# Layer-0 expert blocks: the copy of each block's first weight moves from ScalarE to VectorE

**Profiler page.** The page is one execution under the profiler, slowest core; times in us unless marked ns, Lnnn a source line. Parts: engine busy times, 40 slices in busy tenths (PEclk is TensorE's granted clock), DMA queues, the critical chain, the costliest instruction groups (busy, mean ns, idle before and its releaser), DMA issues.

```text
span 692.7 us, 19629 instructions
## 1 busy us (share of the span) xinstructions
PE 623.7 (90%) x6221; PEld 440.0 (64%) x6222; DVE 470.5 (68%) x1228; ACT 436.2 (63%) x1218; POOL 442.8 (64%) x652
## 2 busy tenths in 40 slices
PE   4788988888988898996899999998999999999993
PEld 3667767678877775773344555556999855555442
DVE  5678785645554518997579888885444488787884
ACT  2565433476776655776665687775444387878893
POOL 7675888889058899982122487843333168878782
PEclk9999999999999999998799999999999999999997
DMA  8995111135667621110010010101222101111110
GB/s 254 285 314 142 42 46 54 48 102 133 104 121 142 130 53 32 31 32 1 1 33 2 13 36 32 36 22 30 69 68 68 55 25 40 34 32 33 33 47 16
DMA packets 69466, 48.34 MB, mean 70 GB/s; under 512 B 8011, under 2 KB 63750, under 8 KB 69382
## 3 DMA queue, kind: packets, MB, share of 16 engines
q1 hardware_dynamic: 62332, 34.09, 18.9%
q0 software_dynamic: 6144, 12.63, 7.4%
q10 hardware_dynamic: 906, 0.55, 0.3%
HBM read 24.00 MB, written 23.24 MB: 68 GB/s over the span
## 4 chain that ended last, share of the span: by engine, by line
PE 52%; DVE 16%; POOL 12%; issue 9%; ACT 6%; DMA 4%; SPq 0%; ACTq 0%; DVEq 0%; POOLq 0%
PE bank L1759 12%; PE bank L1012 7%; PE bank L1739 5%; PE bank L1839 5%; PE bank L1830 5%; POOL yg_first L1056 4%; ACT pb L1904 4%; DVE nmx L2071 3%; DMA xg<-x_half 3%; POOL spacer L1051 2%; PE bank L579 2%; PE bank L1116 2%; PE bank L1126 1%; DVE turns L1398 1%; POOL pool_xy L365 1%
## 5 line engine op out<-in xcount | busy, mean ns | idle before, releaser
L1904 ACT ACTIVATE pb<-bank,nmx 128x512 f32<-128x512 f32 x256 | 173.4, 690 | 65.2 <-DVE nmx L2071 65.0
L2071 DVE TENSOR_REDUCE nmx<-bank 128x2 f32<-128x1024 f32 x128 | 155.1, 1216 | 15.7 <-PE bank L1759 14.7
L1671 POOL TENSOR_TENSOR vs<-vt_first,rz 128x256 f32<-128x256 f32 x64 | 39.3, 615 | 62.1 <-DVE rz L2047 61.5
L1739 PEld LDWEIGHTS bank<-pb,vs 128*32 128x32 f32 x2048 | 54.1, 110 | 37.4 <-issue 22.2
L1739 PE MATMUL bank<-pb,vs 128*32 128x128 f32 x2048 | 68.9, 275 | 2.0 <-POOL vs L1671 2.0
L382 POOL DMA_INDIRECT x_half<-pool_xy,slot x64 | 62.0, 969 | 10.6 <-issue 10.6
L1759 PE MATMUL bank<-qk 64*128 64x512 f32 x256 | 65.6, 622 | 1.6 <-ACT pb L1904 1.5
L1759 PE MATMUL bank<-qk_first 64*128 64x512 f32 x256 | 65.9, 633 | 1.2 <-ACT qk_first L1297 0.7
L1245 ACT ACTIVATE turns<-bank,cols 128x128 f32<-128x128 f32 x148 | 46.2, 363 | 31.1 <-PE bank L1116 29.6
L1671 POOL TENSOR_TENSOR vs<-vt,rz 128x256 f32<-128x256 f32 x64 | 39.2, 615 | 39.1 <-DVE rz L2047 34.9
L1704 POOL COPY xn_all<-w 128x512 f32 x39 | 23.9, 613 | 46.4 <-PE bank L1830 46.4
(11 more groups left out here) (275 smaller groups left out, 1466.8 us busy)
## 6 DMA issues: line engine op xcount, KB each, us to landing
y_half<-ys SPq DMA_DIRECT2D x74, 64.5 KB
x_half<-zero SPq DMA_DIRECT2D x2, 2368.0 KB, 17.1
xg<-x_half SPq DMA_DIRECT2D x74, 64.0 KB
x_sorted<-zero SPq DMA_DIRECT2D x1, 2496.0 KB, 18.9
xn_all<-x_sorted SPq DMA_DIRECT2D x39, 64.0 KB, 1.8
y_sorted<-xn_all SPq DMA_DIRECT2D x39, 64.0 KB, 1.6
x_all<-in_L_attn_x_dram SPq DMA_DIRECT2D x8, 256.0 KB, 5.6
w<-in_L_ffn_W_dram SPq DMA_DIRECT2D x1, 2048.0 KB, 11.0
```

Source lines behind the costliest of these rows:

```text
L1671: pool.tensor_tensor(vs[s][:, :, :], vt[bt % 2][:, n // 2 % TT, :, :].rearrange("p j d -> p (j d)") .unsqueeze(1).broadcast_to([P, 2, D]), ...
L1739: mm = pe.matmul(bank[c * 2 * VD:(c + 1) * 2 * VD, at:at + P], vs[k % SLOTS][:, ab, c * 2 * VD:(c + 1) * 2 * VD], pb[k % SLOTS * 2 + ab][: ...
L1904: act.activation(pb[s + ab][:, :], psum[score_banks(k) + ab], ACT.Exp, bias=nmx[:, s + ab:s + ab + 1], scale=1.0, accum_out=zz[:, s + ab:s ...
L2071: dve.tensor_reduce(nmx[:, s:s + 2], banks[:, score_banks(k):score_banks(k) + 2, :], AX.X, ALU.max, negate=True).then_inc(n_mx, 1)
```

**Timings so far.**

| what | value |
| --- | --- |
| profiled execution, its own time | 694.37 us |
| its span | 692.7 us |
| PE busy | 623.7 us (90%) |
| VectorE busy | 470.5 us (68%) |
| ScalarE busy | 436.2 us (63%) |
| GpSimd busy | 442.8 us (64%) |
| chain that ended last | PE 52%, DVE 16%, POOL 12%, issue 9%, ACT 6%, DMA 4% |

**Computes.**

```python
def _moe(xn, gate_w, gate_b, ew1, eb1, ew2, eb2):       # E = 6, K = 2, D = 128, H = 256
    logits = xn @ gate_w + gate_b
    tw, ti = jax.lax.top_k(logits, K)
    tw = jax.nn.softmax(tw, axis=-1)
    w_full = jnp.sum(tw[..., None] * jax.nn.one_hot(ti, E, dtype=tw.dtype), axis=-2)
    h = jax.nn.gelu(jnp.einsum('bsd,edh->besh', xn, ew1) + eb1[None, :, None, :], approximate=False)
    eo = jnp.einsum('besh,ehd->besd', h, ew2) + eb2[None, :, None, :]
    return jnp.einsum('bse,besd->bsd', w_full, eo)
...
x = x + s * silu(ffn(xn))      # then the same form for layer 1
```

**Patch.** The copy of the first weight is taken out of ScalarE's program and put into VectorE's: copy 0 ahead of the loop, copy i+1 between the store of the transposed rows of block i and the bias addition of block i-3. VectorE reads an expert's number earlier than it did. Waits on `o_up` that a later wait of VectorE implies are left out for the later blocks. ScalarE no longer waits there for the weights' loading and preparation (`ld_w`, `wb_ok`).

```diff
@@ ScalarE
             expert = expert_reader(act, mybir.EngineType.Activation)
-            act.wait_ge(ld_w, N_LD)
-            act.wait_ge(wb_ok, 2)
-
-            def copy_weight(k):
-                e = expert(k)
-                if k >= NW:
-                    act.wait_ge(o_up, k - NW + 1)
-                act.activation(wst0[k % NW][:, :], w_e1[:, bass.ds(e, 1), :].rearrange("p a h -> p (a h)"),
-                               ACT.Copy).then_inc(o_w, 1)
-
-            copy_weight(0)
-            copy_weight(1)
-            expert(2)
             for k in range(NB0):
                 e = expert(k)
-                if k + 2 < NB0:
-                    copy_weight(k + 2)
-                expert(k + 3)
+                expert(k + 1)
                 act.wait_ge(o_up, k + 1)
@@ VectorE
+            def copy_weight(k):
+                e = expert(k)
+                if NW <= k <= LEAD + 1:
+                    dve.wait_ge(o_up, k - NW + 1)
+                dve.tensor_copy(wst0[k % NW][:, :], w_e1[:, bass.ds(e, 1), :].rearrange("p a h -> p (a h)")).then_inc(o_w, 1)
+
             def store_turned(k):
                 dve.wait_ge(o_T, k + 1)
-                if k > 1:
+                if 1 < k <= LEAD:
                     dve.wait_ge(o_up, k - 1)
@@
+            copy_weight(0)
             for i in range(NB0 + LEAD):
-                expert(max(i - LEAD + 2, 0))
+                expert(i + 2)
                 if i < NB0:
                     store_turned(i)
+                if i + 1 < NB0:
+                    copy_weight(i + 1)
                 if i >= LEAD:
                     finish_block(i - LEAD)
```

**Estimate beforehand.** TensorE's transpose and four matmuls, plus 16.5 us waiting for rows, were taken to fill the blocks. Only the start's gain counted: 694.5 - 1.0 = 693.5 us, range 690.5 to 696.5 us, 0.90 chance of within 1%.

**Outcome.** The kernel now needs 0.84% more time.

| | kernel before | changed kernel |
| --- | --- | --- |
| median of the runs made together, 14 of each | 697.14 us | 701.76 us |
| ratio to the kernel before, 95% interval | | 1.0084 [1.0066, 1.0102] |
| profiled execution, its own time | 694.37 us | 701.6 us |
| its span | 692.7 us | 699.9 us |
| ScalarE busy | 436.2 us | 414.1 us |

The kernel is 0.8% slower, outside the range of the forecast. The last line takes the start of the first and of the 74th transpose from the timeline (138.91 and 238.54 us before, 139.41 and 244.06 us after). This stretch, all but the last steps of the blocks, holds 5.0 of the 7.2 us by which the two profiled spans differ; 0.5 us is there before it, and the rest after it. The medians differ by 4.6 us; the other 2.6 of the 7.2 are scatter, as the profiled execution of the kernel before lies 2.8 us under its median and that of the changed kernel at its own.

The account below looks back on a forecast made before the run.

Parts of the forecast that it names:

- The copy is about 0.22 us and hidden in VectorE's turn: VectorE's block turn: copy of 256 elements about 0.22 us, done about 1.1 us in, before the second product ends at about 1.5 us.
- The way to a slower kernel: 0.1 us in each block, about 702 us: VectorE's copy doesn't fit ahead of the addition; 74 x 0.1 = 7.4 us; chance of slower by over 1%: 0.05.
- ScalarE and VectorE have slack, and taking 31 us off ScalarE is worth nothing by itself: Steady blocks: ScalarE waits 29 us, VectorE 28 us; 74 x 0.415 = 31 us off ScalarE counts nothing, as TensorE doesn't wait for it.
- The start gains 1 us, as the Gelu table can be loaded earlier: Start of blocks: without ScalarE's three copies the table load begins about 1.3 us earlier; about 1 us gained, most reaching the end.

**Why the prediction was wrong.**

The change moved 74 copies of 128 x 256 fp32 elements, tile to tile, from ScalarE to VectorE. The kernel became 0.84% slower (ratio 1.0084 [1.0066, 1.0102], 701.76 against 697.14 us), where 1 us of gain was forecast.

**The main cause.** One of the 74 copies took 4.94 us in place of 0.28, and that stall is nearly the whole loss. It began 0.14 us after GpSimd had begun four back-to-back additions of 4.92 us in all, from tile to tile, and ended 0.16 us after them. VectorE's next operations, a bias addition and the store of a transpose, began only as it ended, at 174.16 and 174.36 us. TensorE, which needed that store, stood still for 3.9 us and then ran about 3 us at the granted clock 0.50, the level of 1.2 GHz. Eight blocks around it took 15.15 us in place of 9.79. With a semaphore wait between the four additions, so that a held copy gets in at the next gap, and all 74 copies still on VectorE, the ratio to the kernel before was 0.9999 [0.9964, 1.0034]. With the nine copies near the additions put back on ScalarE it was 1.0017 [0.9990, 1.0043]. With those nine alone moved to VectorE in the kernel before it was 1.0072 [1.0042, 1.0101].

It is the form of the copy that GpSimd's work holds up. Written as a reduction over an axis of one element, the same move of data took 0.41 us in each of 74 calls, also beside the four additions, and the kernel took 694.68 us, ratio 0.9928 [0.9902, 0.9955]. The Trainium skill, page "SBUF — State Buffer", section "Who interferes with whom", says that VectorE and GpSimd share a pair of ports, held whole by whoever starts first; that a copy or `tensor_scalar` in a two-port mode takes it, and that `tensor_reduce` does not on this chip. The traces agree on which form is held: copies for up to 4.94 us, the reduction never (at most 0.420 us). On how long, the measurement is what counts. Behind four GpSimd additions without a wait between them the copy got in after none of the first three, and during GpSimd's indirect DMAs a copy was held in the middle of the instruction alone (numbers in the last section).

Point by point:

- *The copy is about 0.22 us and hidden in VectorE's turn.* Undisturbed it took 0.283 us (the mean of the 19 copies from 175.7 to 201 us, when GpSimd was idle; each is 0.28 in the timeline), and there it was hidden. The estimate took about half of the 0.416 us of a copy of 512 elements; from the two measured times I estimate that some 0.15 us of a copy did not shrink with its size. That miss was small. The step that failed is that the copy was taken to be hidden in every turn: the prediction priced the copy alone and asked only what stands behind it on VectorE, not what GpSimd does at the time. The sum over the 74 copies was 31.6 us, where 74 x 0.283 is 20.9. Of the 10.7 us more, 4.7 are the one stall; the rest is in copies of up to 0.79 us beside GpSimd's indirect DMAs and memsets, and outside the eight blocks the pace did not suffer from them by more than 0.4 us.
- *The way to a slower kernel: 0.1 us in each block, about 702 us.* The time it named was hit (701.76 us) by coincidence, as another mechanism made it. It did name GpSimd's work, but as a stretch of all blocks. The pace up to block 20 and from block 28 on was that of before, within 0.7 and 0.4 us, and with nine copies moved the loss was already whole.
- *ScalarE and VectorE have slack, and taking 31 us off ScalarE is worth nothing by itself.* This held. ScalarE's busy time fell by 22 us (not by 31, as the record of a copy overlaps that of the Gelu before it by about 0.1 us), and its waits for the first product rose from 29.0 to 52.8 us. Slack is only as good as its size in one turn, though: with the waits between the additions VectorE took 0.6 to 0.7 us of delay in each of four turns running, and the eight blocks lost 1.1 us; 4.7 us in one turn cost 5.4.
- *The start gains 1 us, as the Gelu table can be loaded earlier.* This failed. The load is placed behind the wait of the first Gelu for its product, and so it still began after that product: 2.22 us after the first transpose before (141.13 less 138.91), 2.31 us after it now. In the kernel before the product ended at 141.00 us, and the three copies at 141.06, so they held the load up by hardly 0.1 us:

```profile
140.32 0.68 PE L1116 MATMUL bank<-turns 128*128 128x128 f32 x4 [0.24 <-ACT turns L1230]
```

ScalarE's timeline of the changed kernel has it waiting for TensorE. Copy 0 also stands ahead of VectorE's first store of a transpose now, which began 0.84 us after the first transpose and not 0.31:

```profile
140.00 0.22 ACT L1221 ACTIVATE th<-dm 128x32 f32<-128x32 f32 x1
141.72 1.28 ACT L1230 ACT_TABLE_LOAD   x1 [1.50 <-PE bank L1116]
```

- *A hint that the profile before held.* At the stage's end VectorE ran a small `tensor_scalar` from tile to tile on 32 elements, which took 0.63 us there, beside an indirect DMA of GpSimd:

```profile
242.15 0.96 POOL L1056 DMA_INDIRECT yg_first<-y_half,slot  x1 [0.17 <-issue]
...
242.48 0.63 DVE L1372 TENSOR_SCALAR w2t<-th 128x32 f32<-128x32 f32 x1
...
243.11 0.43 POOL L1051 MEMSET spacer<- 128x384 f32 x1
```

It ends at the end of the indirect DMA. In the changed kernel it started between two instructions of GpSimd and took 0.17 us. Behind the stage, VectorE's addition of one tile to another took 0.69 us in four of its eight calls and 1.93 or 1.94 us in the four that ran beside an addition of GpSimd. All eight, and one of the four:

```profile
L1413 DVE TENSOR_TENSOR x_all<-x_all,turns x8: 691/1312/1937, 264.9 to 324.8; 128x512 f32<-128x512 f32 x8
...
282.72 1.94 DVE L1413 TENSOR_TENSOR x_all<-x_all,turns 128x512 f32<-128x512 f32 x1
282.81 1.29 POOL L1075 TENSOR_TENSOR turns<-turns,xn_all 128x512 f32<-128x512 f32 x1
```

The 74 stores of a transpose from PSUM (0.408 to 0.414 us) and the 74 bias additions from PSUM (0.293 to 0.297 us) of the expert blocks never were held. So the profile before already showed two kinds of VectorE instruction that GpSimd holds up, both reading tiles only, beside two that read PSUM and weren't held. The copy reads a tile only; so does the reduction, which was not held, so the operands alone don't decide it.

What stays open: why the form with the reduction came out below the kernel before by 0.5 to 1.0%. A profiled execution shows 0.9 us of it in the blocks. Its five runs reach no lower (693.16 us) than the fastest of the kernel before (692.64), but none is above 695.50, where those of the kernel before go up to 702.97.

**What to carry to other kernels.**

Before a tile-to-tile copy goes to VectorE, lay GpSimd's timeline beside the place: what the copy may cost is set by the longest unbroken run of GpSimd work that it may start in, here 4.9 us, and not by its own 0.28 us. Either give the copy another form, which cost 0.13 us more here and was never held up, or put a wait between GpSimd's instructions, so that no run is longer than VectorE's slack in one turn. In the result, look at an operation's maximum beside its median before summing small costs: one copy of 74 held the loss.

**What the runs showed of the hardware.**

- A held copy waits for the next break in GpSimd's work, not for the end of the one instruction: it took 4.94 us behind four additions of 1.26 us without a wait between them, 0.9 to 1.0 us with one.
- A copy that starts in the middle of an indirect DMA of GpSimd (0.96 to 1.08 us long) is held to that instruction's end, and one near its start or its end isn't. In the changed kernel and in the one with waits between the additions, the 32 copies that started 0.25 to 0.72 us into such an instruction all ended 0.08 to 0.12 us after it. The 18 that started in its first 0.24 us took 0.28 to 0.31 us, and the nine that started 0.82 to 0.91 us into it took 0.28 us. Six that started in the last 0.05 us took 0.59 to 0.63 us, held by the memset behind it, to 0.15 or 0.16 us after its end. Two lines of the changed kernel: the copy ends at 149.34 us, the indirect DMA at 149.25.

```profile
148.28 0.97 POOL L382 DMA_INDIRECT x_half<-pool_xy,slot  x1 [0.17 <-issue]
148.55 0.79 DVE L1338 COPY turns<-w_e 128x256 f32 x1
```

- Not all that GpSimd does holds a copy. During its scaling of `mq` (1.52 us from 174.17 us on, by a record that is rough on this engine) a copy at 174.68 us took 0.28 us; in the kernel with waits between the additions one took 0.45 us beside it. Whether that instruction holds no copy or really ran at another time than its record says was not tried.
- A pause of 3.9 us on TensorE was followed by some 3 us at half the clock. In the eight blocks around it the stretch grew by 5.4 us, so 1.5 us came on top of the pause itself, which is about what the slower matmuls of two blocks account for: three products at 1.06 to 1.08 us in place of 0.61 to 0.62 are 1.4 us. With only the nine copies moved, a pause of 3.7 us was followed by products of 1.06 to 1.19 us.
